# Node stage two of a four-layer graph network: evacuation in groups of 512, whole-chunk splits, transposed rows for stage three

### Which function is being tuned?

```python
edge_index = jnp.stack([src, dst])
deg = jnp.maximum(segment_sum(ones, dst, 50000), 1.0)
h = jnp.maximum(_layernorm(x), 0.0)
x = x + _L0_gnn_ref(h, edge_index, W, b, prelu_a)      # normalised by degrees, h @ W.T, PReLU
h = jnp.maximum(_layernorm(x), 0.0)
x = x + _L1_gnn_ref(h, edge_index, weight, bias)       # normalised by degrees, h @ weight
h = jnp.maximum(_layernorm(x), 0.0)
x = x + _L2_gnn_ref(h, ...)                            # below
h = jnp.maximum(_layernorm(x), 0.0)
x = x + _L3_gnn_ref(h, edge_index, deg, W, b)          # mean over the edges, @ W.T

def _L2_gnn_ref(h, edges_index, coord_diff, We1, be1, We2, be2, Wa, ba, Wn1, bn1, Wn2, bn2):
    row, col = edges_index
    radial = jnp.sum(coord_diff ** 2, axis=1, keepdims=True)
    e = silu(concatenate([h[row], h[col], radial], 1) @ We1 + be1)
    e = silu(e @ We2 + be2)
    e = e * sigmoid(e @ Wa + ba)
    agg = segment_sum(e, row, 50000)
    return silu(concatenate([h, agg], 1) @ Wn1 + bn1) @ Wn2 + bn2
```

### Which lines change?

In stage two, ScalarE evacuates each group of table products (both halves, 512 columns) with one copy into two float32 buffers, where it made two copies of 256 before. The three-way split is then made on the whole chunk: the high part (ScalarE), the rest (VectorE, in place), the middle part (ScalarE), the low part (VectorE). The bias be1 leaves the table products and enters the edge MLP through three more rows of `w_radial`. Zeroing of the sums goes from VectorE to ScalarE. The rows that stage three reads are stored transposed, from ScalarE's copy, so stage three neither transposes nor copies them. The step lists of both stages are written anew, with other lags and orders; those of n = 0, 1 and 4 keep theirs.

```diff
@@ sync
 def load_layer(c, slot, turn):
-    wait(sp, agg_T, 2 * CHUNKS + c - 1)
+    wait(sp, z_out, c - 1)
     sp.dma_start(n_b[slot % 2], by_partition(table[L2])[:, bass.ds(c * CW, CW)]
 ...
 def store_rows(c, slot, turn, n=n):
-    sp.wait_ge(h_ready, n * CHUNKS + c + 1)
+    if n == 2:
+        sp.wait_ge(h_T_kept, c + 1)
+    else:
+        sp.wait_ge(h_ready, n * CHUNKS + c + 1)
     sp.sem_inc(wait_over_s, 1)
     sp.dma_start(by_partition(table[n])[:, bass.ds(c * CW, CW)],
-                 agg_of(c) if n < 2 else n_q[slot]).then_inc(stored[slot], 16)
-lag = 2 if n else 1
-pipeline(sp, CHUNKS, NRING, ([(0, load_layer)] if n == 3 else []) + ([(3, store_x)] if n else []) + [(0, load_x)] +
-         ([(lag + 2, store_rows)] if n < 4 else []) + ([(6, store_ab)] if n == 2 else []))
+                 agg_of(c) if n < 2 else n_y[slot % 2] if n == 2 else n_q[slot]
+                 ).then_inc(stored[slot], 16)
+pipeline(sp, CHUNKS, NRING, {
 ...
+    2: [(2, store_x), (0, load_x), (2, store_rows), (4, store_ab)],
+    3: [(0, load_layer), (3, store_x), (0, load_x), (5, store_rows)],
@@ gpsimd
-    pipeline(pool, CHUNKS, NRING, [(3, rstd), (0, lift)])
+    pipeline(pool, CHUNKS, NRING, [(0, lift), (1, clear), (4, rstd)])
@@ scalar
+def clear(c, slot, turn):
+    act.wait_ge(scaled, CHUNKS + c + 1)
+    act.sem_inc(wait_over_a, 1)
+    nc.scalar.copy(grid(agg_of(c)), zero[:, :].unsqueeze(1).to_broadcast([P, CHUNK, D])
+                   ).then_inc(agg_cleared, 1)
 def keep_h(c, slot, turn):
     act.wait_ge(h_flipped, c + 1)
+    if not (isinstance(c, int) and c < 2):
+        act.wait_ge(stored[(slot - 2) % NRING], TOTAL * 2 + 16 * (turn + (1 if slot >= 2 else 0)))
     wait(act, ab_out, GROUPS_AB * (c - 1))
     nc.scalar.copy(n_y[slot % 2], p_nT[1]).then_inc(h_T_kept, 1)
-def keep_ab(c, slot, turn):
 ...
-        nc.scalar.copy(n_r[slot % 2][:, 4 * k * D:(4 * k + 2 * pairs_) * D].rearrange(
-            "p (a b) -> p a b", b=P), ab_of(k, 1))
-        nc.scalar.copy(a_part(slot, k, 0).rearrange("p (a h) d -> p a h d", h=2),
-                       ab_of(k, 0).rearrange("p a (h d) -> p a h d", d=D)).then_inc(high_kept, 1)
+def keep_ab(k):
+    def stage(c, slot, turn):
+        if k == 0 and not (isinstance(c, int) and c < 2):
+            act.wait_ge(ab_stored[slot % 2], 16 * 2 * two_back(slot, turn))
+        act.wait_ge(ab_out, GROUPS_AB * c + k + 1)
+        nc.scalar.copy(ab_kept(slot, k), ab_of(k)).then_inc(ab_split, 1)
+    return stage
+def high(c, slot, turn):
+    act.wait_ge(ab_split, GROUPS_AB * (c + 1))
+    act.sem_inc(wait_over_a, 1)
+    nc.scalar.copy(a_part(slot, 0), grid(upper(n_ra[slot % 2]))).then_inc(high_kept, 1)
 def middle(c, slot, turn):
-    act.wait_ge(rest_kept, GROUPS_AB * (c + 1))
 ...
+    act.wait_ge(rest_kept, c + 1)
+    act.sem_inc(wait_over_a, 1)
+    nc.scalar.copy(a_part(slot, 1), grid(upper(n_ra[slot % 2]))).then_inc(middle_kept, 1)
+pipeline(act, CHUNKS, NRING, {
 ...
+    2: [(3, keep_ab(3)), (0, clear), (0, keep_T), (3, high), (1, square), (3, middle), (1, root),
+        (2, keep_ab(0)), (2, keep_ab(1)), (1, keep_h), (2, keep_ab(2))],
+    3: [(0, keep_T), (1, activate_z), (3, square)],
@@ vector
 def scale(c, slot, turn, n=n):
 ...
-    if n == 2:
-        dve.wait_ge(scaled, g + 1)
-        dve.sem_inc(wait_over_v, 1)
-        nc.vector.tensor_copy(grid(agg_of(c)), zero[:, :].unsqueeze(1).to_broadcast([P, CHUNK, D]))
 def rests(c, slot, turn):
-    wait(dve, low_kept, c)
-    for k in range(GROUPS_AB):
 ...
+    dve.wait_ge(high_kept, c + 1)
+    dve.sem_inc(wait_over_v, 1)
+    nc.vector.tensor_tensor(n_ra[slot % 2], n_ra[slot % 2], upper(n_ra[slot % 2]),
+                            ALU.subtract).then_inc(rest_kept, 1)
 def centre(c, slot, turn, n=n):
 ...
-    if n >= 2 and not (isinstance(c, int) and c < NRING):
+    if n == 2 and not (isinstance(c, int) and c < NRING):
+        dve.wait_ge(h_flipped, c - NRING + 1)
+    if n == 3 and not (isinstance(c, int) and c < NRING):
         dve.wait_ge(stored[slot], TOTAL * n + 16 * turn)
+pipeline(dve, CHUNKS, NRING, {
 ...
+    2: [(0, scale), (1, residual), (1, centre), (3, rests), (1, variance), (1, normalise), (3, low)],
+    3: [(3, centre), (4, normalise), (3, variance), (2, residual)],
@@ tensor
 def turn_agg(c, slot, turn, n=n):
 ...
-    if n == 3:
-        for j in range(CHUNK // 2):
-            last = nc.tensor.transpose(pair(p_nT[1], j), pair(n_b[slot % 2], j), ident)
     last.then_inc(agg_T, 1)
-def tables_ab(c, slot, turn):
 ...
-        nc.tensor.matmul(p_ab[k % 2][:, 0:2 * P * pairs_], ones[:, :],
-                         bias_ab[:, :].unsqueeze(1).to_broadcast([3, pairs_, 2 * P]), start=True,
-                         stop=False)
+def tables_ab(k):
+    def stage(c, slot, turn):
+        pairs_ = pairs_in(k)
+        if k == 0:
+            pe.wait_ge(h_T_kept, c + 1)
+        wait(pe, ab_split, GROUPS_AB * c + k - 1)
         for j in range(pairs_):
             last = nc.tensor.matmul(p_ab[k % 2][:, 2 * P * j:2 * P * (j + 1)],
-                                    pair(n_y[slot % 2], 2 * k + j), bd_sd[:, :], start=False,
-                                    stop=(j == pairs_ - 1))
+                                    pair(n_y[slot % 2], 2 * k + j), bd_sd[:, :], start=True, stop=True)
         last.then_inc(ab_out, 1)
+    return stage
-pipeline(pe, CHUNKS, NRING, [(2, product), (1, node_mlp), (0, turn_agg)] if n == 3 else
-         [(0, turn_agg), (1, product)] + ([(4, turn_h), (5, tables_ab)] if n == 2 else []))
+pipeline(pe, CHUNKS, NRING, {
 ...
+    2: [(0, turn_agg), (2, tables_ab(0)), (0, product), (2, tables_ab(1)), (1, turn_h),
+        (2, tables_ab(2)), (2, tables_ab(3))],
+    3: [(0, turn_agg), (1, node_mlp), (2, product)],
```

More of the change, by code:

```diff
@@ L57 @@
 W2 = 2 * D
-BIAS_WIDE = 5 * D
+BIAS_WIDE = 4 * D
 SPAN = 2
@@ L65 @@
 RQ = 4
+RAD = 9 * RQ + 3
 HALVES = 2
@@ L221, in gnn_kernel @@
         minus = part(SLOTS)
-        wr_raw, wr_rest, wr_low = (part(D)[0:9 * RQ, :] for _ in range(3))
-        wr_sum, wr_term = (part(4 * D)[0:9 * RQ, :] for _ in range(2))
+        wr_raw, wr_rest, wr_low = (part(D)[0:RAD, :] for _ in range(3))
+        wr_sum, wr_term = (part(4 * D)[0:RAD, :] for _ in range(2))
         row_of_i = part(4).bitcast(I32)
-        row_of, wr_from = (part(4)[0:9 * RQ, :] for _ in range(2))
-        wr_mask = [part(4)[0:9 * RQ, :] for _ in range(3)]
+        row_of, wr_from = (part(4)[0:RAD, :] for _ in range(2))
+        wr_mask = [part(4)[0:RAD, :] for _ in range(3)]
         assert used[0] <= ARENA
@@ L240, in gnn_kernel @@
         q_key = [part(4) for _ in range(RQ)]
-        q_rad = [part(18).bitcast(BF16) for _ in range(RQ)]
+        q_rad = [part(20).bitcast(BF16)[:, 0:RAD] for _ in range(RQ)]
         q_b = [part(4 * D) for _ in range(RQ)]
@@ L247, in gnn_kernel @@
         q_hotT = [t.bitcast(BF16) for t in q_hotT]
-        q_radT = [part(D).bitcast(BF16)[0:9 * RQ, :] for _ in range(2)]
+        q_radT = [part(D).bitcast(BF16)[0:RAD, :] for _ in range(2)]
         q_low = [part(2 * D).bitcast(BF16) for _ in range(2)]
@@ L253, in gnn_kernel @@
         n_x = [part(CW) for _ in range(NRING)]
+        n_b_from = used[0]
         n_b0, n_a0 = part(CW), part(CW)
@@ L259, in gnn_kernel @@
         n_b = [n_b0, part(CW)]
-        n_T, n_y, n_r = ([part(CW) for _ in range(2)] for _ in range(3))
+        n_T_from = used[0]
+        n_T = [part(CW) for _ in range(2)]
+        n_r_from = used[0]
+        n_r1 = part(CW)
+        n_y = [part(CW) for _ in range(2)]
+        n_r = [part(CW), n_r1]
+        n_ra = [n_T[1], n_b0]
         n_q = [part(CW) for _ in range(NRING)]
@@ L305, in gnn_kernel @@
             sem(n) for n in ("payload_step", "payload_ready", "scattered", "sorted_in"))
-        h_flipped, h_T_kept, ab_out, high_kept, rest_kept, middle_kept, low_kept, lifted, agg_zeroed = (
-            sem(n) for n in ("h_flipped", "h_T_kept", "ab_out", "high_kept", "rest_kept", "middle_kept", "low_kept",
-                             "lifted", "agg_zeroed"))
+        h_flipped, h_T_kept, ab_out, ab_split, high_kept, rest_kept, middle_kept, low_kept, lifted, agg_zeroed = (
+            sem(n) for n in ("h_flipped", "h_T_kept", "ab_out", "ab_split", "high_kept", "rest_kept", "middle_kept",
+                             "low_kept", "lifted", "agg_zeroed"))
         ab_stored = [sem(f"ab_stored{k}") for k in range(2)]
@@ L391, in pairs_in, with ab_of, a_part, ab_kept @@
             return min(2, CHUNK // 2 - 2 * k)
[L393 to L401, removed]
+        def ab_of(k):
+            return p_ab[k % 2][:, 0:2 * P * pairs_in(k)].rearrange("p (a w d) -> p a w d", w=2, d=P)
+        def a_part(slot, part_):
+            return n_ap[slot % 2].rearrange("p (t d) -> p t d", d=D3)[:, :, part_ * D:(part_ + 1) * D]
+        def ab_kept(slot, k):
+            at = (n_T_from + CW, n_b_from)[slot % 2]
+            apart = (n_r_from + 3 * CW, n_r_from)[slot % 2] - at
```

(92 more changed lines are left out.)

45 lines of the change are left out of this document (12 added, 33 removed).

### What did one profiled run look like?

One profiled execution on the slowest core, in us unless ns is written; L12 is line 12 of the kernel. 1 busy time (PEld: TensorE's weight loads), 2 busy tenths in 40 slices (PEclk: granted clock), 3 DMA queues, 4 the chain that ended last, 5 costly groups with the idle time before them and its releaser, 6 DMA issues.

```text
span 3993.5 us, 98552 instructions
## 1 busy us (share of the span) xinstructions
PE 2545.4 (64%) x29974; PEld 1973.2 (49%) x29974; DVE 2816.8 (71%) x7264; ACT 1412.5 (35%) x4558; POOL 2259.0 (57%) x2254
## 2 busy tenths in 40 slices
PE   5760266666564555556666677777776787555558
PEld 3430255555453454555444466666665554455547
DVE  8989887778897677776555456666654466677776
ACT  6982233333232111113333355555543343111102
POOL 0000366666677777777770077777664454777770
PEclk9995688888655555557778799999987899555559
DMA  6004211111343111114443344444468665111119
GB/s 154 0 19 162 88 23 23 24 23 23 110 162 121 25 26 26 26 26 138 154 148 144 150 104 100 99 100 100 96 83 69 115 226 193 26 26 26 26 26 257
DMA packets 320080, 346.40 MB, mean 87 GB/s; under 512 B 160381, under 2 KB 237328, under 8 KB 319888
## 3 DMA queue, kind: packets, MB, share of 16 engines
q1 hardware_dynamic: 248610, 286.43, 22.8%
q0 software_dynamic: 69120, 58.87, 12.1%
q10 hardware_dynamic: 2286, 0.31, 0.0%
HBM read 208.52 MB, written 149.69 MB: 90 GB/s over the span
## 4 chain that ended last, share of the span: by engine, by line
PE 24%; issue 22%; DVE 21%; POOL 13%; DMA 7%; ACT 7%; DVEq 5%; ACTq 1%; SPq 0%; POOLq 0%
POOL arena L595 7%; POOL edges_by_src L585 5%; PE psum L1434 4%; DMA arena<-table,arena 4%; DVE arena L1192 3%; ACT arena L678 3%; DVE aggregate L1223 3%; PE psum L1464 3%; DVEq L1228 3%; PE psum L1556 2%; DVE arena L1200 2%; PE psum L1590 2%; PE psum L1579 2%; PE psum L1498 2%; DVE arena L1209 2%
## 5 line engine op out<-in xcount | busy, mean ns | idle before, releaser
L595 POOL DMA_INDIRECT arena<-table,arena x1176 | 1133.7, 964 | 873.6 <-ACT arena L775 560.0
L1498 PE MATMUL psum<-arena 128*128 128x64 bf16 x14112 | 767.7, 228 | 536.4 <-DVE arena L1212 536.1
L1498 PEld LDWEIGHTS psum<-arena 128*128 128x128 bf16 x14112 | 682.7, 121 | 641.8 <-issue 525.3
L604 POOL DMA_INDIRECT arena<-table_b,arena x592 | 565.1, 955 | 474.5 <-ACT arena L795 304.0
L1223 DVE TENSOR_TENSOR aggregate<-aggregate,psum 128x256 f32 x1176 | 491.3, 418 | 82.8 <-DVE aggregate L1223 6.6
L585 POOL DMA_INDIRECT edges_by_src<-meta,position x392 | 436.0, 1112 | 146.5 <-issue 126.2
L1192 DVE TENSOR_SCALAR arena<-col,arena 128x512 bf16<-128x512 f16 x1176 | 375.4, 361 | 143.9 <-issue 100.3
L774 ACT COPY arena<-src_row 128x2 int32 (+1 forms) x588 | 111.9, 190 | 897.2 <-PE psum L1498 879.1
L782 ACT ACTIVATE arena<-psum,minus_big 128x196 bf16<-128x196 f32 x392 | 162.8, 420 | 353.9 <-PE psum L1527 353.9
L718 ACT ACTIVATE arena<-arena 128x896 f32<-128x896 f32 x112 | 106.4, 950 | 422.1 <-DVE arena L1125 422.1
L1525 PE MATMUL psum<-base_digit,select 98*128 98x196 f16 x784 | 147.9, 290 | 153.1 <-DVE arena L1200 152.6
(11 more groups left out here) (244 smaller groups left out, 5406.5 us busy)
## 6 DMA issues: line engine op xcount, KB each, us to landing
arena<-x_scratch SPq DMA_DIRECT2D x140, 448.0 KB, 4.1
arena<-table_a SPq DMA_DIRECT2D x592, 96.0 KB
x_scratch<-arena SPq DMA_DIRECT2D x84, 448.0 KB, 2.8
table<-aggregate SPq DMA_DIRECT2D x56, 448.0 KB, 2.6
table<-arena SPq DMA_DIRECT2D x56, 448.0 KB, 2.6
arena<-table,arena POOLq DMA_INDIRECT x1176, 2.5
table_a<-arena SPq DMA_DIRECT2D x28, 672.0 KB, 3.2
table_b<-arena SPq DMA_DIRECT2D x28, 448.0 KB, 4.0
```

The source lines that it names most:

```text
L595: nc.gpsimd.indirect_dma_start(out=e_raw[slot][:, j * D:(j + 1) * D], out_offset=None, in_=table[l][:, :], in_offset=bass.IndirectOffsetOn ...
L604: nc.gpsimd.indirect_dma_start(out=q_b[slot][:, j * D:(j + 1) * D], out_offset=None, in_=table_b[:, :], in_offset=bass.IndirectOffsetOnAxi ...
L1498: last = nc.tensor.matmul(p_win[third[slot]][:, j * WD + b * D:j * WD + (b + 1) * D], e_win[third[slot]][:, j * WP + b * P:j * WP + (b + 1 ...
```

### What were the times without the change?

| | us |
|---|---|
| device time, median of three | 4012.66 |
| profiled execution | 3995.37 |
| its span | 3993.5 |
| busy: TensorE, VectorE, ScalarE, GpSimd | 2545.4, 2816.8, 1412.5, 2259.0 |
| 2000 to 2100 us (stage two): TensorE, VectorE, ScalarE, GpSimd | 63.14, 57.10, 36.54, 71.87 |
| 2100 to 2200 us (stage two): TensorE, VectorE, ScalarE, GpSimd | 63.45, 57.90, 36.33, 0.00 |
| 3200 to 3300 us (stage three): TensorE, VectorE, ScalarE, GpSimd | 85.33, 69.13, 44.48, 53.21 |

### What did the forecast say?

The prediction took loops of waits across engines to bound both node stages. Savings of 140 us in stage two and 35 in stage three, together 175 of 4012.66 us, gave 3838 us, range 3785 to 3900.

### Did it help?

Run time went down by 5.7%.

The kernel takes 3778.3 us (median of four runs, 3771.17 to 3780.71) against 4005.39 us for the kernel before in the same comparison: a ratio of 0.9431, with an interval of 0.9409 to 0.9454. It is faster by about 227 us; 175 us had been forecast, and the time lies 7 us under the stated range.

A forecast was written before the change was run, and what follows sets the result against it.

The forecast's parts named there:

- Stage two is held by a ring through three engines: Node stage two: a loop through VectorE, TensorE and ScalarE, not any one engine, sets the step of 16.98 us.
- the product's place: Stage two: TensorE's product is issued between the table groups, as part of breaking the loop; no size of its own.
- The removed work: Stage two: bias matmuls and VectorE's zeroing leave, listed with the reordering under breaking the loop; no separate saving given.
- A step of 10 to 11.5 us for the new stage two, taken as 11: Stage two: VectorE's eight passes, 8.7 us, plus reciprocal and waits; at 11 us, 28 chunks save 168 us.
- the term for the waits between them: Stage two: waits between VectorE's dependent passes, which with the reciprocal raise 8.7 us to 10 to 11.5 us a step.
- the 140 us forecast for this stage: Stage two: saving counted from 168 us, after some 30 us taken back by missed waits and the tail.
- some 30 had been put down: Stage two: waits the count misses and the tail take back some 30 us of the 168 us saved.
- Stage three, 6.5 us a step and 35 us: Stage three: opening a ring cuts the step from 8.10 to near 6.5 us; 42 us saved, 35 counted.
- the 7 us that the forecast took off its 42: Stage three: the forecast reckoned 28 x 1.5 = 42 us saved but counted only 35.
- Slower, at 20 us a step with VectorE and TensorE in series: Stage two: shorter lags put 10 us of each engine in series, losing 84 us, giving 4097 us; slower had chance 0.03.

### Why was the prediction wrong in size and right in the main cause?

The kernel went from 4005.39 to 3778.3 us, a ratio of 0.9431; 3838 us had been predicted, in a range of 3785 to 3900.

**The main cause.** The new step lists open a ring of waits in each of the two node stages. A step is the median of the 27 steps of a stage. With the whole change in place but stage two's old lists put back on its four engines, the kernel took 3944.37 us and a step 17.04 us, as before (16.98); with the new lists a step takes 9.50 us. With stage three's old lists alone put back it took 3817.94 us, 44 us over the changed kernel by the ratios, at 8.11 us a step (8.01 before, 6.55 after). These two cover the 178 and 44 us that the stages lost in the trace.

**Stage two is held by a ring through three engines: right.** VectorE's residual released TensorE's product; transpose of h and tables followed in order; ScalarE evacuated; and VectorE stood in its subtraction, with the next step's residual behind it in its list. With the old lists otherwise kept, the split of the tables moved to a later step and the residual put ahead of it, a step fell from 17.04 to 12.46 us. With the split moved to a later step but the residual behind it, a step took 20.77 us and the kernel 4031.45 us; a store of the tables had come into the ring there as well. Between these two runs ScalarE's high part and SyncE's store moved as well, so the runs alone do not show that it was the residual; that it waited behind the subtraction is read from the chain of the slower one. The prediction gave the lag ("rows that were evacuated a step earlier") and the product's place as the cut, and did not name the order inside VectorE's list; the lag without that order gained nothing. What the product's place is worth was not measured by itself.

**The removed work was listed beside the order, as if both broke the ring: only the order did.** With bias matmuls and VectorE's zeroing put back under the new lists the kernel took 3783.49 us, not told apart from the changed kernel, and a step 10.24 us. So this work is worth 0.74 us a step once VectorE sets the pace. Under the old lists it shortened its own part of the ring (the tables from 4.99 to 2.81 us, VectorE's passes from 5.14 to 4.36), but the whole-chunk high part and rest, which the same change brought, took 2.35 us back and slower transposes 0.7, and the ring stayed as long as it was. What the whole-chunk split is worth under the new lists was not run; by the lengths in the trace of the kernel before, an estimate is 0.5 us a step of VectorE's, one subtraction of 1.09 us for three of 0.425 and one of 0.292.

**A step of 10 to 11.5 us for the new stage two, taken as 11: the step that failed.** It is 9.50 us. The eight passes and the reciprocal were sized well: their mean lengths in the trace of the kernel after sum to 8.95 us. What failed is the term for the waits between them: it was guessed at 1 to 2.5 us, and 0.55 us is left for it. The new list puts another chunk's pass into the longest of these waits: the subtraction runs while ScalarE squares. What remains is at most 0.37 us ahead of one pass. One step of VectorE in the kernel after (start, length, instruction, idle time before it; the next step's scaling starts at 1949.53):

```profile
1940.02 1.08 DVE L1092 TENSOR_TENSOR arena<-aggregate,dinv 128x896 f32 x1
1941.02 1.08 DVE L1121 TENSOR_TENSOR arena<-arena,psum 128x896 f32<-128x896 f32 x1
1942.24 1.09 DVE L1130 TENSOR_REDUCE arena<-arena 128x14 f32<-128x896 f32 x1
1943.50 1.15 DVE L1138 SCALAR_TENSOR_TENSOR arena<-arena 128x896 f32<-128x896 f32 x1 [0.18 <-DVE arena L1130]
1944.57 1.08 DVE L1098 TENSOR_TENSOR arena<-arena 128x896 f32<-128x896 f32 x1
1945.78 1.09 DVE L1145 TENSOR_REDUCE arena<-arena 128x14 f32<-128x896 f32 x1
1947.24 0.24 DVE L1155 RECIPROCAL arena<-arena 128x14 f32<-128x14 f32 x1 [0.37 <-ACT arena L747]
1947.52 1.09 DVE L1158 SCALAR_TENSOR_TENSOR arena<-arena 128x896 f32<-128x896 f32 x1
1948.53 1.08 DVE L1104 TENSOR_TENSOR arena<-arena 128x896 bf16<-128x896 f32 x1
```

At 9.50 instead of 11 us, 28 steps save 42 us more, and that is about the whole difference between the 140 us forecast for this stage and the 178 measured. The other terms held: the old step was read rightly, at 16.98 us, and of 28 x (16.98 - 9.50) = 209 us the trace gives 178, so 31 us were taken back where some 30 had been put down. That this came out is partly luck. It had been put down to missed waits and the tail; the largest part of it is that the last six steps of the old stage were short already, 73 us together and not 102.

**The scatters of GpSimd were left out.** Before, the last one was issued at 2089 us and the stage ended at 2283, so they cost nothing. Now they are issued one behind the other from 1794 to 2104 us, past VectorE's last pass at 2088, and from that pass to the edge stage it is 23.6 us instead of 10.6. With the last 24 of them left out it was 10.8 us and the stage 12 us shorter (the kernel took 3759.64 us). So about 12 us of the gain stay behind an engine that was never on this stage's path. In the stage's total they are made up for at its start, where with the shorter lags the first low part follows the first scaling by 33.4 us instead of 46.1.

**Stage three, 6.5 us a step and 35 us: right in cause, near in size.** The ring was what bound it, as forecast. The seven transposes gained nothing of their own: with them out and the old lists in, a step took 8.11 us. The step fell from 8.01 to 6.55 us, 28 x 1.46 = 41 us, and the stage lost 44: the 7 us that the forecast took off its 42 were not lost. The forecast had TensorE at 6.1 us and VectorE at 6 as the bound. VectorE sets the new step: from 3030 to 3130 us it is never idle for more than 0.3 us ahead of a pass, and waits there only for passes of its own, while TensorE waits 0.35 us a step for GpSimd's copy of the sums. The margin is small, as TensorE was busy for 94.3% and VectorE for 93.5% of the time from 3000 to 3100 us. VectorE is that full partly for a reason that the sum did not hold: its normalisation takes 1.82 us instead of 1.08 (below).

**Slower, at 20 us a step with VectorE and TensorE in series: it did not come.** A ring of that length (20.77 us) is what the run with the split a step later, but still ahead of the residual, showed: this kernel is as sensitive to its lists as that fear assumed.

### What carries over to other kernels?

Where several engines are each half idle, follow the chain for one period and find the wait behind which an engine keeps work that others need; put that work ahead of the wait in the engine's list, and fill the wait with another chunk's pass. A larger lag alone does not do it, and work removed from a ring gains nothing if the same change puts as much on it elsewhere. Once this ring was open, the sum of the busiest engine's passes was nearly the step (8.95 of 9.50 us): start from that sum, add little, and look at what ran in the old stage's shadow, here 202 scatters, for the new end.

### What did the runs show of the hardware?

GpSimd and VectorE slow each other in the new stage three. The two engines in the kernel after (L591 is GpSimd's copy of the sums, L1138 VectorE's centring, L1158 its normalisation):

```profile
3058.98 1.79 POOL L591 COPY arena<-aggregate 128x896 f32 x1
```

```profile
3058.89 1.09 DVE L1138 SCALAR_TENSOR_TENSOR arena<-arena 128x896 f32<-128x896 f32 x1 [0.18 <-DVE arena L1130]
3059.90 1.82 DVE L1158 SCALAR_TENSOR_TENSOR arena<-arena 128x896 f32<-128x896 f32 x1
```

The same copies took 0.93 us before and the same normalisation 1.08. Under the old lists they hardly met in time; with stage three's old ones back GpSimd's copies took 0.93 us and the normalisation 1.08 again. After GpSimd's last chunk, VectorE's step in the same stage falls from 6.55 to 5.92 us with the normalisation at 1.08 to 1.09. The Trainium skill, "SBUF — State Buffer", section "Who interferes with whom", has a VectorE instruction with two SBUF inputs contend with a GpSimd instruction that reads SBUF, over a shared pair of ports that is locked for one of them at a time. The trace agrees in its spans: the copy that began 0.09 us behind L1138 lasts 1.79 us, and the normalisation behind it 1.82. Nothing was run to take the contention away.

The scatters show something alike: in one step of stage two those that began during the scaling or the rest of a chunk took 1.70 us, one that began during the normalisation 1.38, the others 0.97:

```profile
1940.25 1.70 POOL L606 DMA_INDIRECT edges_by_src<-meta,position  x1 [0.31 <-issue]
1942.25 0.97 POOL L606 DMA_INDIRECT edges_by_src<-meta,position  x1 [0.30 <-issue]
...
1948.08 1.38 POOL L606 DMA_INDIRECT edges_by_src<-meta,position  x1 [0.30 <-issue]
```

Over the whole stage (1800 to 2105 us) the 51 that began during the scaling or the rest, both with two inputs in SBUF, took 1.7 us on average, and the 48 that began during one of the two sums, with one input, 0.97 us; in the kernel before, the 35 that began during a subtraction with one of its inputs in PSUM took 0.97 us as well. The mean of all scatters rose from 1.12 us (1900 to 2000 us before) to 1.27 us (1900 to 2000 us after), which is part of why they now end last. This is read from two traces, and no run was made for it.

TensorE's clock followed the ring. From 1850 to 2050 us the granted clock was 0.80 of 2.4 GHz before, 0.70 with stage two's old lists back and less work, and 0.99 after; one matmul of the product took 432, 432 and 283 ns on average. In a step of the kernel before, TensorE was busy for 1.0 of 5.2 us ahead of the product, which then ran at 0.51 (1.2 GHz) for 4.2 us with its bias; the transposes of h and the tables behind it ran at 1.00 (2.4 GHz). With the old lists back the product and the transposes both ran at 0.50, and the tables at 0.98. After, the product takes 1.83 us without its bias, where it took 3.3. So the low clock was a part of the old ring's length. What it cost was not divided from the rest, and the new step is set by VectorE.
